# Attention scores of a vision tower: queries and keys apart, on four quarters of the array

## The edit

The prepared weights are now the transposed query and key weights themselves, and a step makes queries and keys of each head pair (two heads of 64 rows) apart. A score matmul contracts 64 rows, with 64 columns and 64 moving columns; the head of a pair chooses the row half and the PSUM bank, the place the column half. Scores of both tiles are one block before the mixes of both. The mix and the projection share one PSUM bank, which frees a second bank for scores and transposes. The fp32 copy of z is gone, and VectorE, ScalarE and GpSimd run some of their work in another order.

```diff
-        kq = sb("kq", [P, HEADS, 2, P], at=one)
+        qk = sb("qk", [P, 2, PAIRS, 2, P], at=one)
...
+        s_ps = ctx.enter_context(nc.psum_tensor("s_ps", [P, 2, 512], F32))
...
-        s_ps, t_ps, y_ps, h_ps = bank[4:8]
+        z_ps, z2_ps, t_ps = bank[4], bank[5], bank[6]
+        y_ps, h_ps = bank[7][:, 0:2 * D], bank[7][:, 2 * D:4 * D]
...
# GpSimd, one step
-                    for e in range(2):
-                        shift(n, e)
-                        divide(n, e)
+                    shift(n, 0)
+                    shift(n, 1)
+                    divide(n, 0)
+                    divide(n, 1)
...
# ScalarE
-                act.activation(zT_hi[:, :, :], s_ps[:, 0:2 * P].rearrange("p (a t) -> p a t", t=P), ACT.Copy)
-                act.activation(zT[:, :, :], s_ps[:, 0:2 * P].rearrange("p (a t) -> p a t", t=P),
+                act.activation(zT_hi[:, :, :], z_ps[:, 0:2 * P].rearrange("p (a t) -> p a t", t=P),
                                ACT.Copy).then_inc(zT_done, 1)
...
                 if n.real():
+                    take_vw(n, 1, 0)
+                    take_vw(n, 1, 1)
                     exponent(n, 0)
-                    for e in (1, 0):
-                        for q in range(2):
-                            take_vw(n, e, q)
...
                     exponent(n, 1)
-                    take_p(n, 0)
+                    take_vw(n, 0, 0)
+                    take_vw(n, 0, 1)
                 if last.real():
                     take_z2(last)
+                if n.real():
+                    take_p(n, 0)
...
# TensorE: keys
-                for q in range(2):
-                    mm = mm3(kq_ps[i][:, q * 2 * P:(q + 1) * 2 * P], qk_hi[:, q, i, :], qk_lo[:, q, i, :],
+                for j in range(2):
+                    t = i // 2 * 2 + j
+                    mm = mm3(kq_ps[i][:, j * 2 * P:(j + 1) * 2 * P], qk_hi[:, i % 2, t, :], qk_lo[:, i % 2, t, :],
                              zT_hi[:, :, :].rearrange("p a t -> p (a t)"), zT_lo[:, :, :].rearrange("p a t -> p (a t)"),
                              True, True)
...
-            def scores(n, e):
+            def scores(n):
                 pe.wait_ge(kq_done, n.count(4, 4))
-                if e == 0:
-                    until(pe, z2T_done, n.count(2, -4))
-                else:
-                    pe.wait_ge(masked, n.count(2, 1))
-                for a in range(2):
-                    t = slice(a * IMAGES, (a + 1) * IMAGES)
-                    mm = pe.matmul(s_ps[t, :], zT[:, e, t], kq[:, :, e, t], start=True, stop=True)
+                until(pe, z2T_done, n.count(2, -4))
+                for e in range(2):
+                    for t in range(PAIRS):
+                        for r in range(2):
+                            for a in range(2):
+                                rows, s = slice(r * DH, (r + 1) * DH), slice(a * IMAGES, (a + 1) * IMAGES)
+                                k = (e * PAIRS + t) * IMAGES
+                                mm = pe.matmul(s_ps[s, r, k:k + IMAGES], qk[rows, 0, t, e, s], qk[rows, 1, t, e, s],
+                                               start=True, stop=True)
                 mm.then_inc(s_ready, 1)
...
# mix, e == 0
+                    if m.plus(2).real():
+                        pe.wait_ge(h0_done, m.count(2, 6))
# project, e == 0
+                    if m.plus(-3).real():
+                        pe.wait_ge(h1_done, m.count(2, -4))
...
# TensorE, one step
-                for e in range(2):
-                    if n.real():
-                        scores(n, e)
-                    if prev.real():
-                        mix(prev, e)
+                if n.real():
+                    scores(n)
+                if prev.real():
+                    mix(prev, 0)
+                    mix(prev, 1)
...
                     project(emb, 0)
+                    project(emb, 1)
                 if n.real():
                     turn_p(n, 0)
-                if emb.real():
-                    project(emb, 1)
...
# VectorE, one step
                     apply_mask(n, 0)
+                    apply_mask(n, 1)
                     maximum(n, 0)
-                    apply_mask(n, 1)
-                finish_norms(n)
+                finish_z(n)
                 if n.real():
-                    sum_and_invert(n, 0)
                     maximum(n, 1)
-                    move_vw(n, 0)
-                    move_vw(n, 1)
...
+                if n.plus(-2).real():
+                    finish_z2(n.plus(-2))
                 if prev.real():
                     add_attention(prev, 0)
                     add_attention(prev, 1)
...
                 if n.real():
+                    sum_and_invert(n, 0)
+                if key.real():
+                    dve.wait_ge(zT_done, key.count(1, 1))
+                    dve.tensor_tensor(zT_lo[:, :, :], z_ps[:, 0:2 * P].rearrange("p (a t) -> p a t", t=P),
+                                      zT_hi[:, :, :].bitcast(F32), ALU.subtract).then_inc(zT_lo_done, 1)
+                if n.real():
+                    move_vw(n, 0)
+                    move_vw(n, 1)
                     sum_and_invert(n, 1)
```

More of the change, by code:

```diff
@@ L194, in build @@
         z = sb("z", [P, 2, D], at=one)
-        zT = sb("zT", [P, 2, P], at=one)
         zT_hi = sb("zT_hi", [P, 2, P], F32R, at=one)
         zT_lo = sb("zT_lo", [P, 2, P], F32R, at=one)
-        kq = sb("kq", [P, HEADS, 2, P], at=one)
+        qk = sb("qk", [P, 2, PAIRS, 2, P], at=one)
         sm = sb("sm", [P, 2, HEADS, IMAGES], at=one)
@@ L239, in build @@
         two.close()
-        bank = [ctx.enter_context(nc.psum_tensor(f"bank{i}", [P, 512], F32)) for i in range(8)]
+        bank = [ctx.enter_context(nc.psum_tensor(f"bank{i}", [P, 512], F32)) for i in range(4)]
+        s_ps = ctx.enter_context(nc.psum_tensor("s_ps", [P, 2, 512], F32))
+        bank += [s_ps[:, 0, :], s_ps[:, 1, :]]
+        bank += [ctx.enter_context(nc.psum_tensor(f"bank{i}", [P, 512], F32)) for i in range(6, 8)]
         xT_ps = bank[0:2]
-        wide = bank[2:4]
         kq_ps = bank[0:4]
         vw_ps = [bank[2:4], bank[0:2]]
-        s_ps, t_ps, y_ps, h_ps = bank[4:8]
+        z_ps, z2_ps, t_ps = bank[4], bank[5], bank[6]
+        y_ps, h_ps = bank[7][:, 0:2 * D], bank[7][:, 2 * D:4 * D]
         tw_in, bias_in, attn_w_in, mlp_w_in = sem("tw_in"), sem("bias_in"), sem("attn_w_in"), sem("mlp_w_in")
@@ L532, in _ @@
                                ACT.Copy).then_inc(prep_ev, 1)
-            for q in range(2):
-                act.wait_ge(prep_pe, 4 + q)
-                act.activation(qk_hi[:, q, :, :], bank[4 + q][:, :].rearrange("p (k e) -> p k e", e=D),
-                               ACT.Copy, scale=DH ** -0.5).then_inc(prep_hi, 1)
+            for k, scale in enumerate((DH ** -0.5, 1.0)):
+                act.wait_ge(prep_pe, 4 + k)
+                act.activation(qk_hi[:, k, :, :], bank[4 + k][:, :].rearrange("p (t e) -> p t e", e=D),
+                               ACT.Copy, scale=scale).then_inc(prep_hi, 1)
             for q in range(2):
@@ L569, in take_kq @@
                 if i == 0:
-                    until(act, s_ready, m.count(2, 0))
-                act.activation(kq[:, 2 * i:2 * i + 2, :, :],
-                               kq_ps[i][:, :].rearrange("p (h a t) -> p h a t", a=2, t=P),
+                    until(act, s_ready, m.count(1, 0))
+                t = i // 2 * 2
+                act.activation(qk[:, i % 2, t:t + 2, :, :],
+                               kq_ps[i][:, :].rearrange("p (t e k) -> p t e k", e=2, k=P),
                                ACT.Copy).then_inc(kq_done, 1)
@@ L583, in take_z2 @@
                 w0 = m.turn * (2 * GRID) + (m.k // HALF_W * 2 * GRID + m.k % HALF_W * 2)
-                both = s_ps[:, 2 * P:4 * P].rearrange("p (e a b) -> p b a e", e=2, a=2)
+                both = z2_ps[:, 0:2 * P].rearrange("p (e a b) -> p b a e", e=2, a=2)
                 for a in range(2):
@@ L719, in _ @@
             mm.then_inc(prep_pe, 1)
-            for q in range(2):
+            for k, raw in enumerate((wq_raw, wk_raw)):
                 for t in range(PAIRS):
-                    r = slice(q * DH, (q + 1) * DH)
-                    mm = pe.matmul(bank[4 + q][:, t * P:(t + 1) * P], wk_raw[r, t, :], wq_raw[r, t, :], start=True, stop=True)
+                    mm = pe.transpose(bank[4 + k][:, t * P:(t + 1) * P], raw[:, t, :], ident[:, :])
                 mm.then_inc(prep_pe, 1)
@@ L767, in turn_both @@
                     for e in range(2):
-                        mm = pe.transpose(s_ps[:, (2 + e) * P:(3 + e) * P], z2[:, e, :], ident[:, :])
+                        mm = pe.transpose(z2_ps[:, e * P:(e + 1) * P], z2[:, e, :], ident[:, :])
                     mm.then_inc(z2T_ready, 1)
@@ L772, in turn_both @@
                     for e in range(2):
-                        mm = pe.transpose(s_ps[:, e * P:(e + 1) * P], z[:, e, :], ident[:, :])
+                        mm = pe.transpose(z_ps[:, e * P:(e + 1) * P], z[:, e, :], ident[:, :])
```

(18 more changed lines are left out.)

## The program it belongs to

```python
h = patch_embed(x, tok_w, tok_b)          # 64 images, 196 places, 128 features
z = layernorm(h)                          # then attention among the 64 images of a place
q, k, v = z @ Wq.T, *split(z @ Wkv.T)     # 8 heads of 64
scores = einsum('qbhd,kbhd->qkbh', q, k) * 64 ** -0.5
prob = softmax(where(causal, -1e6, scores), axis=1)
h = h + einsum('qkbh,kbhd->qbhd', prob, v) @ Wo.T
h = h + moe_ffn(layernorm(h))             # six experts, router by place mean
```

## Where the time went without the edit

| What | Value |
|---|---|
| profiled execution | 1105.23 us, span 1103.5 us, mean granted clock 0.99 |
| PE busy | 1059.7 us (96%) |
| PEld busy (weight loads) | 921.3 us (83%) |
| DVE, ACT, POOL busy | 792.7, 791.3, 229.3 us |
| chain that ended last | PE 94% |
| scores matmul (L811) | x392, 105.7 us, mean 614 ns |
| mix matmul (L831) | x1568, 105.1 us, mean 276 ns |
| keys matmuls (L704 to L706) | x1176, 336.2 us |

### One profiled run, no edit

How to read it: one execution, slowest core, us unless ns; L and a number is a source line. 1 busy time by engine, 2 the same in 40 slices (tenths; PEclk the granted TensorE clock), 3 DMA queues, 4 the chain that set the end, 5 groups by cost and what they waited for, 6 DMA issues and landing times.

```text
span 1103.5 us, 23655 instructions
## 1 busy us (share of the span) xinstructions
PE 1059.7 (96%) x7739; PEld 921.3 (83%) x7739; DVE 792.7 (72%) x2325; ACT 791.3 (72%) x1673; POOL 229.3 (21%) x255
## 2 busy tenths in 40 slices
PE   3899999999999999999999999999499999999998
PEld 3788888888888888888888888887399999999997
DVE  1466677676677676676766777777678888888887
ACT  1567777777777777777677777777388888888885
POOL 2122222222232222222322232222200000000000
PEclk9999999999999999999999999999799999999999
DMA  9760706062416423460527060000001111111111
GB/s 180 151 106 11 111 21 101 6 110 51 71 25 94 76 43 53 69 101 16 82 40 111 11 106 11 11 11 11 25 16 44 45 45 44 44 44 44 44 44 47
DMA packets 114621, 62.74 MB, mean 57 GB/s; under 512 B 90939, under 2 KB 114264, under 8 KB 114520
## 3 DMA queue, kind: packets, MB, share of 16 engines
q1 hardware_dynamic: 114232, 60.98, 30.4%
q10 hardware_dynamic: 288, 0.46, 0.2%
HBM read 48.58 MB, written 12.85 MB: 56 GB/s over the span
## 4 chain that ended last, share of the span: by engine, by line
PE 94%; DVE 2%; SPq 1%; ACT 1%; DMA 1%; issue 0%; POOL 0%; DVEq 0%
PE bank L756 13%; PE bank L706 12%; PE bank L704 12%; PE bank L705 12%; PE bank L811 9%; PE bank L831 8%; PE bank L745 6%; PE bank L799 5%; PE bank L801 4%; PE bank L800 4%; PE bank L930 4%; PE bank L818 4%; PE bank L944 1%; SPq L293 1%; PE bank L768 1%; PE bank L773 1%
## 5 line engine op out<-in xcount | busy, mean ns | idle before, releaser
L562 ACT ACTIVATE vw<-bank 64x512 f32<-64x512 f32 x294 | 173.9, 592 | 30.9 <-PE bank L801 25.0
L655 ACT ACTIVATE g<-bank,b_col 128x392 f32<-128x392 f32 x256 | 150.4, 588 | 53.4 <-PE bank L706 44.2
L1035 DVE TENSOR_TENSOR sm<-bank,mask 128x512 f32<-128x512 f32 x98 | 67.7, 691 | 145.0 <-PE bank L811 145.0
L472 POOL TENSOR_TENSOR sm<-sm,smax 128x512 f32<-128x512 f32 x98 | 102.2, 1043 | 285.3 <-DVE smax L1040 285.3
L479 POOL TENSOR_TENSOR pe_<-pe_,sinv 128x512 f32<-128x512 f32 x98 | 102.5, 1046 | 282.5 <-DVE sinv L1054 282.5
L571 ACT ACTIVATE kq<-bank 128x512 f32<-128x512 f32 x196 | 117.2, 598 | 53.3 <-PE bank L706 35.4
L756 PE MATMUL bank<-twT,xT 128*128 128x128 f32 x1176 | 153.3, 281 | 0.0
L1225 DVE TENSOR_TENSOR g_lo<-g,g_hi 128x392 fp32r<-128x392 f32 x192 | 108.5, 565 | 54.0 <-ACT g_hi L663 51.2
L590 ACT ACTIVATE pe_<-sm 128x512 f32<-128x512 f32 x98 | 62.9, 642 | 117.2 <-POOL sm L472 117.1
L756 PEld LDWEIGHTS bank<-twT,xT 128*128 128x128 f32 x1176 | 140.3, 193 | 6.2
L831 PEld LDWEIGHTS bank<-vw,pT 128*64 128x64 f32 x1568 | 96.5, 139 | 52.3 <-issue 51.7
(11 more groups left out here) (141 smaller groups left out, 2310.0 us busy)
## 6 DMA issues: line engine op xcount, KB each, us to landing
xbuf<-in_x SPq DMA_DIRECT2D x84, 448.0 KB, 10.2
h_dram<-h SPq DMA_DIRECT2D x98, 64.0 KB, 2.1
h_in<-h_dram SPq DMA_DIRECT2D x64, 98.0 KB
out<-o_sb SPq DMA_DIRECT2D x64, 98.0 KB
w_raw<-in_L_ffn_W SPq DMA_DIRECT2D x2, 511.5 KB
w_raw<-in_L_ffn_W SPq DMA_DIRECT2D x2, 448.0 KB
tw_raw<-in_L_tok_w ACTq DMA_DIRECT2D x1, 384.0 KB, 3.2
wq_raw<-in_L_attn_Wq SPq DMA_DIRECT2D x1, 256.0 KB, 3.9
```

The source lines that it names most:

```text
L562: act.activation(vw[q * IMAGES:(q + 1) * IMAGES, e, a, :, :], vw_ps[e][q][a * IMAGES:(a + 1) * IMAGES, :].rearrange("p (t f) -> p t f", f= ...
L655: act.activation(g[:, ring(j, s, halves, 4), :], bank[ring(j, s, halves, 3)][:, 0:PT], ACT.Gelu, bias=b1_col[:, t:t + 1]).then_inc(gelu_do ...
```

## Expected

TensorE was taken to bound the kernel, busy 15.11 of 15.12 us a step. Scores save 0.23 us, less some 0.03 for a tiling switch: 49 x 0.2 = 10 us, giving 1096 us, range 1066 to 1132.

## Measured

The edit cost 1.0% of the run time.

The changed kernel takes 1116.88 us (median of four runs, 1116.81 to 1117.63) against 1105.81 us for the kernel before (median of four): 1.0102 of the time, interval 1.0084 to 1.0119. Slower, by 11.1 us or 0.23 us for each of the 49 steps.

What follows compares the result with a forecast made beforehand.

Steps and rivals of the forecast that it cites:

- the 1119 us that it gave for score matmuls at 32 ns each: Score matmuls on TensorE: if the small matmuls with their weight loads issued at 32 ns, the kernel would take 1119 us.
- normalises for the second norm later, with as little room: VectorE's normalisation for the second norm: comes later in the step with as little room; no time was put on it.
- The term on TensorE: Score matmuls, 64 of 64 columns at 24 ns: 1.55 us instead of 1.78, 0.23 us less a step, less some 0.03.
- the perfect split into four quarters: Score matmuls on TensorE: half the columns and twice the quarters of the mix's records would give 16 ns each, 1.0 us.
- The feared 32 or 40 ns: Slower issue of the small score matmuls: 40 ns gives 2.56 us, about 1144 us; 32 ns gives 1119; slower had chance 0.38.
- The 0.03 us set aside for one more switch of the array's tiling: TensorE, each step: one more switch of the array's tiling costs some 0.03 us, taken off the gain on scores.
- ScalarE's row of copies: ScalarE, first value copy to last key copy: about 10 us in a row, a few tenths left before the next scores.
- The waits added for the PSUM bank that mix and projection share: Mix and projection sharing one bank: only adds waits that end long before they matter; no cost was counted.

## Looking back

### Why the prediction was wrong

It said 1096 us (1066 to 1132) and faster; the kernel took 1116.88 us, 1.0% slower. That this lies inside the range is luck: the range was built on the pace of the score matmuls, and these became faster than expected (without the clash told below the kernel takes 1060 us, under the range); the time was lost elsewhere. So the 1119 us that it gave for score matmuls at 32 ns each comes near the result by coincidence.

- **Main cause of the outcome: GpSimd's subtraction of the row maximum, 1.04 us, now runs beside VectorE operations that it holds up, and TensorE waits for their result.** In the new order one of the small Newton operations that give the norms their standard deviation takes 1.04 us instead of 0.16, and one normalisation of 0.34 takes 1.07. The normalised tile of the second norm, which TensorE transposes, comes 1.6 us later than without this, and TensorE waits 1.06 us for it in a step. With GpSimd made to wait until that tile is written, and nothing else changed, the kernel took 1060.43 us instead of 1116.88; with VectorE's old order of masks, maxima and normalisations put back alone 1060.51 us. So the clash costs 56 us, and without it the change gains 4%.
- **That it is the clash and not the place in VectorE's queue** is shown by the added wait, which left VectorE's order as it was, and by the dose: with the maximum subtracted from half of the elements the subtraction and the Newton operation both took 0.61 us, and the kernel 1080.47 us.
- The Trainium skill ("SBUF — State Buffer", section "Who interferes with whom") says that VectorE shares a pair of SBUF ports with GpSimd, that a VectorE instruction with two SBUF inputs or in a two-port mode (`tensor_scalar` can be) contends with a GpSimd instruction that reads SBUF, that the later of the two blocks fully, and that `tensor_reduce` never contends. The traces agree in the times: the Newton operation reads two SBUF tensors and ends 0.02 us after GpSimd, the normalisation (a `tensor_scalar`) 0.08 us after, while a sum (a `tensor_reduce`) that starts beside a running subtraction keeps its 0.69 us. The ports themselves, and the mode that the normalisation ran in, no run here shows.
- **The step that failed.** The prediction said of VectorE only that it "normalises for the second norm later, with as little room", and gave this no price, so it counted on the durations of before, as if they held in any company. The room itself was nearly as it said: without the clash the second norm's tile is ready 0.55 us before TensorE asks for it. With the clash there is none. In the old order the first subtraction ran beside a mask that reads PSUM and ended 0.03 us before the Newton operations began; the new order put a second mask ahead of the first maximum, and with it the subtraction onto them, and the second maximum between the two pairs of normalisations, and with it the second subtraction onto the last of them. That these would run side by side was to be read off the diff and the old timeline; what it costs was not, as no such pair ran together there.
- **The term on TensorE was right in direction and too small.** The pace of 64 small score matmuls was taken as 24 ns, 1.55 us; they took 1.09 us, 17 ns each on average at a granted clock of 1.00, almost the perfect split into four quarters that the prediction put at 16 ns. With the mix 0.16 us shorter as one block and a group of transposes 0.13 us shorter, TensorE needs 0.98 us less a step, not 0.2: 48 us, of which the two kernels without the clash show 45. The feared 32 or 40 ns did not come. The 0.03 us set aside for one more switch of the array's tiling is a term that no run shows by itself; the times here are from start to start and hold any such switch.
- **ScalarE's row of copies** was feared to eat part of a larger gain. It did not: in either kernel without the clash TensorE's waits for its key copies sum to 0.5 us in 635 us. The waits added for the PSUM bank that mix and projection share show in no view of TensorE's waits.

### What to carry to other kernels

When a change reorders VectorE or GpSimd, look which instructions will now run side by side, and not only whether each result is in time: an operation on two SBUF tensors, or a `tensor_scalar` from SBUF to SBUF, beside a GpSimd instruction can last as long as that instruction, here 1.04 us instead of 0.16. A busy time that rises with the same instruction count was the sign of it here (VectorE's 792.7 to 862.9 us), and a single added wait on the engine with slack can be worth more than the change itself. Here it turned 1.0% slower into 4.0% faster.

### What I had not expected of the hardware

- 64 fp32 records of 64x64 weights and 64 columns, each with a weight load, go through four quarters at 17 ns each on average, 1.09 us by the starts; in the trace of the changed kernel four of them start 6 to 7 ns apart, and the next four as a rule begin 58 ns after the first of these. The Trainium skill ("TensorE: Matmul & The Clock Gate", section "Wait — 56ns, not 53.3ns?") gives about 25 ns as the least distance of two matmul starts, which would make 1.6 us, as an estimate from that figure. Across four quarters the measurement is shorter, and decides.
- How little decides who is held up: the Newton operation that starts 0.02 us after GpSimd's first subtraction lasts as long as that, 1.04 us, while a normalisation that starts 0.16 us before the second subtraction keeps its 0.34 us and the next one, started 0.09 us after the subtraction, takes 1.07.
- Half the elements do not halve GpSimd's subtraction: 0.61 us for 256 columns, 1.04 us for 512.
